# A graph network with experts: constant slots for the edge sums, a later wait for row constants, and another order of weight pieces

### Which function is being tuned?

```python
xn = layernorm(x)
# branch 1: encoder to h [1250, 256], then three layers
for i in range(3):
    z = h + segment_sum(h[src], dst, num_segments=1250)
    z = relu(z @ Wa[i] + ba[i]) @ Wb[i] + bb[i]
    h = h + relu(layernorm(z) * ng[i] + nb[i])
# branch 2: linear attention over all nodes, 16 heads of 64
q, k, v = split(xn @ w_qkv); q = elu(q) + 1; k = elu(k) + 1
mix = (q @ (k.T @ v)) / (q * sum(k)) @ w_out + b_out
x = x + gnn(...) + mix
# 64 experts of width 768, top 8 of each node
x = x + sum over the 8 of weight * (silu(xn2 @ w_gate[e].T) * (xn2 @ w_up[e].T)) @ w_down[e].T
```

### What does the change do?

Each window gets seven fixed slots, whose addresses are constants in the program, and a loop in the eighth for the groups that are left, run at least once. The keys are first copied to a small tile; the source tiles of four and of three groups are made by one instruction each. The first group of a window is at most NGROUP - 8. The sync engine no longer awaits the row constants at the end of the widening stage; VectorE awaits them at the start of the messages. In the experts ScalarE splits the last six pieces (the down projection) of the next expert ahead of the two scaled copies to `yo`, and no longer behind them.

```diff
-            nc.vector.tensor_scalar(first, first, float(NGROUP - 2), None, ALU.min)
+            nc.vector.tensor_scalar(first, first, float(NGROUP - RG), None, ALU.min)
...
-            nc.vector.tensor_scalar(count, count, 2.0, None, ALU.max)
+            nc.vector.tensor_scalar(count, count, -float(RG - 1), 1.0, ALU.add, ALU.max)
...
 # TensorE, window(v)
-                def group(done, fresh):
-                    pe.wait_ge(hot_ready, done + 1)
-                    slot = pe.snap(done & (RG - 1))
-                    for s in range(CG):
-                        mm = nc.tensor.matmul(m.ps[0:TP, 4 + v % 2, 0:T * WN],
-                                              m.hotb[0:CE, bass.ds(slot * CG + s, 1), :].rearrange("p o b -> p (o b)"),
-                                              m.hotk[0:CE, bass.ds(slot * CG + s, 1), :].rearrange("p o b -> p (o b)"),
+                def group(slot, fresh):
+                    for s in range(CG * slot, CG * slot + CG):
+                        mm = nc.tensor.matmul(m.ps[0:TP, 4 + v % 2, 0:T * WN], m.hotb[0:CE, s, :], m.hotk[0:CE, s, :],
                                               start=(fresh and s == 0), stop=True, skip_group_check=True)
-                    mm.then_inc(hot_free, 1)
-
-                group(before, True)
-                with pe.Fori(1, groups) as j:
-                    group(pe.snap(before + j), False)
+                    return mm
+
+                for slot in range(RG - 1):
+                    pe.wait_ge(hot_ready, v * (RG - 1) + slot + 1)
+                    group(slot, True).then_inc(hot_free, 1)
+                with pe.Fori(0, spare) as j:
+                    pe.wait_ge(spare_ready, before + j + 1)
+                    group(RG - 1, False).then_inc(spare_free, 1)
...
 # VectorE, make_window(v)
-                with dve.Fori(0, groups) as j:
+                near = m.near[0:CE, v % 2]
+                nc.vector.tensor_copy(near, m.ekey[0:CE, :, bass.ds(first * CG, CG * (RG - 1))])
+                dve.drain()
+                for a, b in ((0, RG // 2), (RG // 2, RG - 1)):
+                    if v:
+                        dve.wait_ge(hot_free, (v - 1) * (RG - 1) + b)
+                    sources_of(a, b - a, near[:, 1, CG * a:CG * b])
+                    for slot in range(a, b):
+                        for s in range(CG * slot, CG * slot + CG):
+                            k = nc.vector.tensor_scalar(m.hotk[0:CE, s, :], m.iota16[0:CE, 0:T * WN],
+                                                        near[:, 0, s:s + 1], float(-T * WN * v),
+                                                        ALU.subtract, ALU.is_equal)
+                        k.then_inc(hot_ready, 1)
+                with dve.Fori(0, spare) as j:
...
+                    nc.vector.tensor_copy(m.far[0:CE], m.ekey[0:CE, :, bass.ds(group * CG, CG)])
+                    dve.drain()
+                    dve.wait_ge(spare_free, before + j + 1)
+                    sources_of(RG - 1, 1, m.far[0:CE, 1, :])
                     for s in range(CG):
-                        nc.vector.tensor_scalar(m.hotk[0:CE, bass.ds(slot * CG + s, 1), :].rearrange("p o b -> p (o b)"),
...
+                        k = nc.vector.tensor_scalar(m.hotk[0:CE, CG * (RG - 1) + s, :], m.iota16[0:CE, 0:T * WN],
+                                                    m.far[0:CE, 0, s:s + 1], float(-T * WN * v),
+                                                    ALU.subtract, ALU.is_equal)
+                    k.then_inc(spare_ready, 1)
+                    dve.drain()
...
 # widening stage, sync engine
-            sp.wait_ge(w.rows_in, 32)
...
 # messages, VectorE
+            dve.wait_ge(w.rows_in, 32)
...
 # experts, ScalarE, block_work
+                act.wait_ge(down_done, k + 1)
+                if more:
+                    high(e + 1, *range(GUP, PIECES))
                 act.wait_ge(meta_ready, k + 3)
                 act.wait_ge(landed, k + 1)
-                act.wait_ge(down_done, k + 1)
                 for half in range(2):
                     nc.scalar.activation(m.yo[:, half * 512:half * 512 + 512], m.ps[:, 4 + half, :], ACT.Copy,
                                          scale=m.meta[:, 2, 2:3]).then_inc(y_ready, 1)
-                if more:
-                    high(e + 1, *range(GUP, PIECES))
```

More of the change, by code:

```diff
@@ L194, in memory @@
     m.ekey = sb("ekey", [P, 2, CHUNKS])
+    m.near = view(19434, 2 * 2, CG * (RG - 1)).rearrange("p (v k) n -> p v k n", v=2)
+    m.far = view(19434 + 4 * CG * (RG - 1), 2, CG)
     m.den = m.ekey[:, :, :].rearrange("p a b -> p (a b)")[:, 0:418]
@@ L267, in build @@
         attention(nc, m, w, wqkv, rows)
-        messages(nc, m, wa, wb)
+        messages(nc, m, w, wa, wb)
         combine(nc, m, w, x, wd1, wd2, wout, gatew, xn2, out)
@@ L587, in attention @@
         kv_step, kv_kept = sem("kv_step"), sem("kv_kept")
+        spare_ready, spare_free = sem("spare_ready"), sem("spare_free")
         hot_ready, hot_free, win_done, win_kept = sem("hot_ready"), sem("hot_free"), sem("win_done"), sem("win_kept")
@@ L617, in window @@
             def window(v):
-                groups = pe.value_load(m.rngi[0:1, 1, v:v + 1], min_val=2, max_val=NGROUP)
-                before = pe.value_load(m.rngi[0:1, 2, v:v + 1], min_val=0, max_val=2 * WINDOWS * NGROUP)
+                spare = pe.value_load(m.rngi[0:1, 1, v:v + 1], min_val=1, max_val=NGROUP)
+                before = pe.value_load(m.rngi[0:1, 2, v:v + 1], min_val=0, max_val=WINDOWS * NGROUP)
                 if v >= 2:
                     pe.wait_ge(win_kept, v - 1)
-                def group(done, fresh):
-                    pe.wait_ge(hot_ready, done + 1)
-                    slot = pe.snap(done & (RG - 1))
-                    for s in range(CG):
-                        mm = nc.tensor.matmul(m.ps[0:TP, 4 + v % 2, 0:T * WN],
-                                              m.hotb[0:CE, bass.ds(slot * CG + s, 1), :].rearrange("p o b -> p (o b)"),
-                                              m.hotk[0:CE, bass.ds(slot * CG + s, 1), :].rearrange("p o b -> p (o b)"),
-                                              start=(fresh and s == 0), stop=True, skip_group_check=True)
-                    mm.then_inc(hot_free, 1)
-                group(before, True)
-                with pe.Fori(1, groups) as j:
-                    group(pe.snap(before + j), False)
+                def group(slot, fresh):
+                    for s in range(CG * slot, CG * slot + CG):
+                        mm = nc.tensor.matmul(m.ps[0:TP, 4 + v % 2, 0:T * WN], m.hotb[0:CE, s, :], m.hotk[0:CE, s, :],
+                                              start=(fresh and s == 0), stop=True, skip_group_check=True)
+                    return mm
[5 more added lines that the diff above has]
+                    group(RG - 1, False).then_inc(spare_free, 1)
                 pe.drain().then_inc(win_done, 1)
-            pe.drain().then_inc(hot_free, RG)
+            pe.drain().then_inc(spare_free, 1)
             for n, (i, t) in enumerate(steps):
@@ L771, in keep_pair, with sources_of @@
                 v.then_inc(kv_kept, 1)
-            def make_window(v):
-                first = dve.value_load(m.rngi[0:1, 0, v:v + 1], min_val=0, max_val=NGROUP - 2)
-                groups = dve.value_load(m.rngi[0:1, 1, v:v + 1], min_val=2, max_val=NGROUP)
-                before = dve.value_load(m.rngi[0:1, 2, v:v + 1], min_val=0, max_val=2 * WINDOWS * NGROUP)
-                with dve.Fori(0, groups) as j:
+            def sources_of(slot, n, sources):
+                both = [CE, CG * n, TP]
+                return nc.vector.tensor_tensor(m.hotb[0:CE, CG * slot:CG * (slot + n), :],
+                                               sources.unsqueeze(2).to_broadcast(both),
+                                               m.iota16[0:CE, 0:TP].unsqueeze(1).to_broadcast(both), ALU.is_equal)
@@ new lines, in make_window @@
+            def make_window(v):
+                first = dve.value_load(m.rngi[0:1, 0, v:v + 1], min_val=0, max_val=NGROUP - RG)
+                spare = dve.value_load(m.rngi[0:1, 1, v:v + 1], min_val=1, max_val=NGROUP)
+                before = dve.value_load(m.rngi[0:1, 2, v:v + 1], min_val=0, max_val=WINDOWS * NGROUP)
+                near = m.near[0:CE, v % 2]
[12 more added lines that the diff above has]
+                with dve.Fori(0, spare) as j:
@@ L778, in make_window @@
                     group = dve.snap(nc.s_assert_within(
-                        first + j, 0, NGROUP - 1,
+                        first + j + (RG - 1), 0, NGROUP - 1,
                         skip_runtime_bounds_check_because="the count ends at the last group"))
[L781 to L784, removed]
+                    nc.vector.tensor_copy(m.far[0:CE], m.ekey[0:CE, :, bass.ds(group * CG, CG)])
@@ L785, in make_window @@
+                    dve.drain()
+                    dve.wait_ge(spare_free, before + j + 1)
+                    sources_of(RG - 1, 1, m.far[0:CE, 1, :])
```

(5 more changed lines are left out.)

### Where does the old version spend its time?

One profiled execution on the slowest core, in us unless ns is written; L12 is line 12 of the kernel. 1 busy time (PEld: TensorE's weight loads), 2 busy tenths in 40 slices (PEclk: granted clock), 3 DMA queues, 4 the chain that ended last, 5 costly groups with the idle time before them and its releaser, 6 DMA issues.

```text
span 4402.0 us, 64806 instructions
## 1 busy us (share of the span) xinstructions
PE 3999.5 (91%) x19065; PEld 3138.5 (71%) x19066; DVE 2605.4 (59%) x3914; ACT 1797.8 (41%) x2835; POOL 648.8 (15%) x1116
## 2 busy tenths in 40 slices
PE   3888889597994899999999999999999999999999
PEld 2566668454442788878777888787878778777777
DVE  4455556623466575576566654767665656777774
ACT  3211111111101464465455553656554545566663
POOL 0000000000000222222222221222221112222221
PEclk7988889798997999999999999999999999999999
DMA  2000000100312686686686765878775767888884
GB/s 76 27 13 17 20 20 22 44 0 0 118 59 74 212 279 216 210 294 222 220 273 214 236 221 173 291 252 282 223 256 173 243 210 243 273 299 286 278 277 126
DMA packets 216506, 767.41 MB, mean 174 GB/s; under 512 B 23657, under 2 KB 27105, under 8 KB 216297
## 3 DMA queue, kind: packets, MB, share of 16 engines
q1 hardware_dynamic: 183894, 648.15, 41.5%
q0 software_dynamic: 32544, 118.38, 11.6%
HBM read 699.05 MB, written 67.39 MB: 174 GB/s over the span
## 4 chain that ended last, share of the span: by engine, by line
issue 36%; DMA 21%; POOL 6%; POOLq 5%
DMA out<-late,idx 21%; POOL late L1614 3%; POOLq L1613 2%; POOL meta L1606 2%; POOL meta L1608 1%; POOLq L1609 1%; POOLq L1634 1%; POOLq L1605 1%; POOLq L1603 1%; POOL meta L1602 0%; POOLq L1627 0%; POOLq L1632 0%; POOLq L1637 0%; POOLq L1630 0%; POOLq L1638 0%
## 5 line engine op out<-in xcount | busy, mean ns | idle before, releaser
L1376 PE MATMUL ps<-whi,xT 128*128 128x512 f32 x5136 | 1632.3, 393 | 2.1 <-DVE xT L1532 2.1
L1516 DVE TENSOR_TENSOR wlo<-late,whi 128x1024 fp32r<-128x1024 f32 x1152 | 1346.3, 1221 | 200.1 <-ACT whi L1440 196.3
L1440 ACT ACTIVATE whi<-late 128x1024 fp32r<-128x1024 f32 x1152 | 1156.2, 1061 | 148.1 <-DMA late<-in_weights 145.3
L1376 PEld LDWEIGHTS ps<-whi,xT 128*128 128x128 f32 x5136 | 967.6, 188 | 203.1 <-issue 2.5
L1376 PE MATMUL ps<-wlo,xT 128*128 128x512 f32 x2568 | 1002.4, 390 | 0.0
L1395 PE MATMUL ps<-whi,hxT 128*128 128x512 f32 x2568 | 695.2, 400 | 0.0
L1376 PEld LDWEIGHTS ps<-wlo,xT 128*128 128x128 f32 x2568 | 484.0, 188 | 97.5
L1540 DVE TENSOR_TENSOR late<-ps,late 128x256 f32<-128x256 f32 x321 | 134.7, 422 | 689.4 <-ACT late L1454 627.5
L1395 PEld LDWEIGHTS ps<-whi,hxT 128*128 128x128 f32 x2568 | 469.9, 190 | 88.0
L1454 ACT ACTIVATE late<-ps 128x256 f32<-128x256 f32 x321 | 122.5, 382 | 655.7 <-PE ps L1376 600.4
L1395 PE MATMUL ps<-wlo,hxT 128*128 128x512 f32 x1284 | 349.3, 394 | 0.0
(11 more groups left out here) (245 smaller groups left out, 4125.3 us busy)
## 6 DMA issues: line engine op xcount, KB each, us to landing
late<-in_weights SPq DMA_DIRECT2D x1152, 512.0 KB, 5.5
arena<-in_wqkv SPq DMA_DIRECT2D x48, 256.0 KB, 2.6
arena<-in_x POOLq DMA_DIRECT2D x10, 500.0 KB, 9.1
out<-arena SPq DMA_DIRECT2D x10, 500.0 KB
xn<-arena SPq DMA_DIRECT2D x10, 500.0 KB
arena<-in_wout SPq DMA_DIRECT2D x1, 4096.0 KB, 21.6
late<-in_rows SPq DMA_DIRECT2D x1, 3125.0 KB
arena<-in_x SPq DMA_DIRECT2D x6, 500.0 KB
```

The lines of the kernel that those rows point to most:

```text
L1376: mm = nc.tensor.matmul(m.ps[:, i, :], m.xT[a][:, c, :], m.third[i][b][:, c, :], start=(c == 0 and (a, b) == PARTS[0]), stop=(c == DC - 1 ...
L1440: nc.scalar.activation(piece(m.whi, q), m.raw[q % RAW], ACT.Copy).then_inc(hi_done, 1)
L1516: nc.vector.tensor_tensor(piece(m.wlo, q), m.raw[q % RAW], piece(m.whi, q).bitcast(F32), ALU.subtract).then_inc(lo_done, 1)
```

### How fast was the old version?

| what | value |
|---|---|
| median of three runs | 4395.99 us (4390.76 to 4404.95) |
| profiled execution: its own time / span | 4403.9 us / 4402.0 us |
| TensorE matmul / weight load busy | 91% / 71% |
| VectorE / ScalarE / GpSimd busy | 59% / 41% / 15% |
| granted TensorE clock, 290 to 670 us / 2000 to 4390 us | 0.88 / 0.99 |
| TensorE busy, 2000 to 4390 us | 2317.95 of 2390 us |
| window loops on TensorE | 25 windows, 223.6 to 674.1 us, 184 groups |
| VectorE's idle time ahead of one window's first group (at 414.39 us) | 2.21 us |
| one projection matmul to the next, at the full clock | 0.12 us, 24 a step |

### Did it help?

Change in run time: -3.4%.

The changed kernel takes 4243.6 us (median of four runs, 4242.2 to 4252.7) where the kernel before takes 4396.7: a ratio of 0.9655, 95% interval 0.9643 to 0.9667. That is 153 us saved.

A forecast was written before the change was run, and what follows sets the result against it. TensorE was taken to set the pace of the window sums, with VectorE nearly binding after the change. 4396 - 90 (windows) - 3 (row constants) + 7 (experts) = 4310 us, range 4265 to 4355.

The forecast's parts named there:

- TensorE sets the pace before, and its register work is the reason: Window sums: TensorE, not VectorE, sets the pace; eight groups take 8.4 us though 16 matmuls need 3.4, the rest mostly register work.
- The period of a window with its three steps falls from 18.0 us to 14.4, 90 us saved: 25 windows, each with three projection steps: 3.6 us saved per period, 90 us in all.
- TensorE's own period of 13.5 us: Window plus three projection steps on TensorE: 9.2 us for the steps plus 4.3 for seven groups and a spare.
- VectorE, which I let bind at 13.7 us: VectorE's window work: compares 5.8, keys and loop 2.0, register loads 2.2, cuts, finishes and low parts 3.7; nearly binds.
- cuts, finishes and low parts: Other VectorE work in each window's period, taken as 3.7 us of its 13.7.
- The clock: TensorE's granted clock in the window stage, put at 0.88 and named among the reasons for the slow count matmuls.
- The row constants: 3 us: Transfer holding back the message weights, TensorE idling 39.8 us; both on one queue, so 3 us saved, 20 if they overlap.
- The experts: +7 us: Copy of y moved behind six pieces: SiLU up to 1.27 us later, mostly hidden, 0.1 us a block over 63 blocks.

The follow-up runs named there:

- the other order: The changed kernel with the two message-weight transfers issued ahead of the row constants on the same queue: 4216.3 us, ratio 0.9581.

### Why the direction was right and the size wrong

The main cause of the 153 us is that both engines of the window sums lost the register work around each group: 131.6 us of the profiled difference lie in that stage (481.5 to 349.9 us). It took both. With TensorE's loop put back in registers alone, the changed kernel took 4348.4 us (stage 448.0), with VectorE's alone 4327.5 us (stage 433.8), against 4243.6 us (stage 349.9). Read from the kernel before by these stages, giving constants to VectorE alone saves 33.5 us, to TensorE alone 47.7, to both 131.6.

The forecast missed by 66 us. In the traces, which lie 8 us further apart than the medians, 42 us of that come from the windows and 37 from the experts, less 3 for the row constants.

- **TensorE sets the pace before, and its register work is the reason.** Right, but only half of it. Each pair of count matmuls came 1.1 us after the last, though 16 in a row take 3.55 us, 0.44 a pair. The idle time on the weight loads that the forecast counted with it is this line of the trace before (215 to 690 us):

```profile
L627 PEld LDWEIGHTS ps<-arena 125*125 x368 | 52.0, 143 | 129.0 <-issue 112.6
```

  VectorE stood close behind at 1.29 us a group, and the forecast did not say that its loop had to go as well: with constants on TensorE alone the stage still takes 433.8 us.
- **The period of a window with its three steps falls from 18.0 us to 14.4, 90 us saved.** This step failed, and it is the largest part of the miss.

  From the first count matmul of the first window to that of the last, 24 periods, it was 444.2 us (223.5 to 667.7) and is 317.1 (224.7 to 541.8): 18.5 us a period before and 13.2 after, 132 us for 25.

  Three terms were off. The 18.0 us came from a stretch of 25 window loops with only 24 times three steps between them, half a microsecond too little. TensorE's own period of 13.5 us was nearly right: for seven groups and a spare group with its loop I took 3.0 + 1.3 us, but all 16 matmuls take 3.55 us, and no idle time shows ahead of the loop's; the three steps take 9.6 us where I had 9.2. The largest error is VectorE, which I let bind at 13.7 us, with a margin on top that made it 14.4. In the trace after it loads registers for 1.5 us and not 2.2, and the two rows below are its first and last for one window, 7.1 us of work where I had 7.8:

```profile
402.10 0.18 DVE L786 COPY arena<-ekey 125x28 f32 x1 [1.52 <-issue]
408.61 0.60 DVE L807 TENSOR_SCALAR arena<-iota,arena 125x500 bf16<-125x500 int16 x2
```

  For the cuts, finishes and low parts I had 3.7 us, from a stretch that held the splitting of weight pieces. On average it is 2.9 us, as in the whole stage only 28 pieces of 0.69 us fall on 25 windows. So VectorE needs about 11.5 us of a period of 13.2 and does not bind: TensorE waits only 0.3 us for its compares in the whole stage.
- **The clock** was named in the forecast but had no term of its own; it sits in the 9.2 us for three steps, which are counted at the full clock. Before, the granted clock was 0.87, and 123 us of the stage's 481.5 were at the lower level of 1.2 GHz; after, it is 5 of 349.9 us. All 19 falls of the clock in that stage came while count matmuls ran, in bursts of 0.68 us with 0.4 us of idle time between. A window's count matmuls took 7.5 us on average and take 3.6, which is 98 of the 132 us; three steps went from 11.0 to 9.6 us untouched, 33 us in all. Zero matmuls in the gaps, with nothing else changed, took the stage from 481.5 to 449.9 us with 5 us at the lower level, and the kernel from 4399.9 to 4369.6 us: about 30 us of the old stage were clock. The Trainium skill has the two levels and that the gate follows how busy the array has been (TensorE: Matmul & The Clock Gate, section "What's actually happening"); this trace agrees, as the lower level was all but gone once the gaps were filled.
- **The row constants: 3 us.** The forecast had the message weights issued earlier, but queued behind the row constants. Right in its mechanism, a little high: nothing was gained (the stretch up to the first message matmul went from 194.2 to 194.6 us). In the kernel before the transfer of the row constants ran alone like this (third number from the end: the clock; then the DMA share and GB/s):

```profile
850.00:860.00 10.00, 0.00 (x0) 0.00 (x0) 0.00 (x0) 0.00 (x0) 0.00 (x0) 0.50 0.30 128
860.00:870.00 10.00, 0.00 (x0) 0.00 (x0) 0.00 (x0) 0.00 (x0) 0.00 (x0) 0.50 0.30 128
```

The Trainium skill says that a transfer is spread over the largest number of engines, up to 16, that divides the slowest dimension of both its sides (DMA: Bandwidth & Descriptors, "Why a DMA increments its semaphore by 16 and not by 1"). That is 5 for 125 rows and 16 for 128; the share of 0.30 agrees. The Trainium skill also says that each engine takes a queue's descriptors in order (same page, "Queues, rings and completion order"). By these two rules the weights end only when those five engines get to them, and the time with the other order agrees; which engine did what no run here shows.
- **The experts: +7 us.** This step failed too, in its sign, and by nearly as much: they became 29.9 us shorter, 37 us from the forecast. The reorder alone took 24 us off the kernel before (ratio 0.9950). I had read one block, where the fifth piece waits for its transfer, took it that an earlier start of the first four is then lost, and let a later SiLU delay VectorE's product. The rows of the whole execution say otherwise, here before and then after:

```profile
L1516 DVE TENSOR_TENSOR wlo<-late,whi 128x1024 fp32r<-128x1024 f32 x1152 | 1346.3, 1221 | 200.1 <-ACT whi L1440 196.3
PE ps L1385 <- DVE late L1540: 83.4, 67, 2.8
```

```profile
L1534 DVE TENSOR_TENSOR wlo<-late,whi 128x1024 fp32r<-128x1024 f32 x1152 | 1350.3, 1221 | 160.0 <-ACT whi L1458 156.9
PE ps L1403 <- DVE late L1558: 64.9, 49, 2.4
```

  VectorE's wait for split pieces fell from 196.3 to 156.9 us although ScalarE's wait for transfers rose from 145.3 to 199.8, and TensorE's wait for the product fell from 83.4 to 64.9 us. Some 11 us more are TensorE's busy time, while the stage's time at 1.2 GHz fell from 42.9 to 26.5 us. Moving the copies of y between the fourth and the fifth piece changed nothing (4245.5 us against 4243.6), so having the last two down pieces ahead of y adds nothing, and the gain is in the first four. Fewer than four were not tried.

What stays open is how the experts' gain divides between the waits and the clock. In the same runs another wait fell, ahead of GpSimd's scatter of y, here before and then after:

```profile
POOL out L1635 <- issue: 353.6, 107, 6.7
```

```profile
POOL out L1653 <- issue: 96.8, 107, 0.9
```

It was not tried whether that has a part in it. Nothing shows that it has: in both traces none of TensorE's waits in the experts ends on GpSimd or a scatter, and each of ScalarE's waits ahead of the copies of y ends on the down projection's matmuls.

### What carries over to other kernels?

In this kernel a loop whose slots come from registers cost its engine issue time for every turn (0.4 us on TensorE, 0.35 on VectorE), and where a producer and a consumer both run such a loop, the gain of unrolling one is capped by the other: here 33 us for the producer alone, 48 for the consumer alone, 132 together, so price both before forecasting either. The issue gaps on TensorE cost twice here, once as idle time and once through the clock: the three steps beside a window went from 11.0 to 9.6 us without being touched. So look also at what runs beside the gaps, and at a whole stage instead of one stretch of it, for a mean such as VectorE's 11.5 us a window and for a wait such as the one in the experts. And moving a wait did not help a transfer that stayed queued behind another; reordering the issues did, by 27 us.

### What did the runs show of the hardware?

- With gaps of 0.4 us between TensorE's bursts of 0.68 us in every window, 123 of 481.5 us of the stage ran at 1.2 GHz; with 920 zero matmuls in these gaps it was 5 of 449.9 us, and the kernel was 30 us faster.
- Registers for a loop of one turn, behind matmuls with constant addresses, cost TensorE nothing ahead of that loop's matmuls that the timeline shows (16 matmuls in 3.55 us).
- A transfer with 125 rows kept the DMA engines 0.30 busy for 27 us when it was alone. With one of 128 rows issued behind it on the same queue, that one took 28.1 us to landing instead of 6.7.
